# Half of a token mix moved into a feed-forward stage, and layer 1's pieces spread over the stages ahead of them

## The chip, the cores and the metric

The kernel runs on the 8 cores of one Trainium2 chip, each core on one sequence of the batch (2048 tokens of 1024 values), with no exchange between cores. The time is the device time in microseconds (us) of the slowest core. A core has TensorE (PE), VectorE (DVE), ScalarE (ACT), GpSimd (POOL) and SyncE (SP, which here issues most DMAs). Each runs its own list of instructions in order, and they wait for each other through semaphores.

## What is computed

```python
xn = layernorm(x)
# layer 0: recurrence over a token-shift mix, gated by a ternary feed-forward
xs = cat(xn[1024:], xn[:1024]) * g + xn * (1 - g)        # g = sigmoid(gates)
z  = layernorm(xs) * ln_w + ln_b
wkv = exp(-exp(tf) * (z @ key.T)) * (z @ value.T)        # N = 64
st[t] = st[t-1] * exp(td) + wkv[t]
h = gelu(xn @ tern(W1).T + b1)                           # 4096 wide
x = x + (st @ ow.T) * silu(h @ tern(W2).T + b2)
# layer 1
xn = layernorm(x);  q = round(xn * 127 / max|xn|)        # per token
dt = clip(softplus(q @ tern(W_dt).T ...), .001, 1);  b, c = clip(q @ tern(W_x).T ...)
h[t] = exp(dt*A) * h[t-1] + dt * b     (by prefix products)
out = x + h * tanh(c) * silu(xn @ tern(W_ffn).T)
```

`tern(w)` is w divided by the mean of its absolute values, rounded and clipped to -1, 0, 1: the whole matrix must be there and summed before its first block can be made.

## The kernel before, in words

The 2048 tokens are 4 groups of 512. Layer 0's result of group 0 needs its states only, but group a's mix needs group a+2's tokens, and the states run through the groups in order.

**First norm and mix.** 16 tiles of 128 tokens are loaded, normalised (`stat`, `nmr` on VectorE, xtok on ScalarE, L914), transposed on TensorE (L380) and copied out (`evac`, L568). The mix then has 32 chunks n (4 groups a of 8 chunks c of 128 features): `mix_a` on POOL (L1139) writes one half to mixt, `mix_b` on VectorE (L612) makes xs, ScalarE squares it to sqx (L948), and TensorE adds three matmuls (L405 keys and values, L406 mean, L407 mean of squares) into PSUM banks 4 and 5 or 6 and 7. xs, sqx and mixt have two buffers each. Behind the eighth chunk of a group come the steps `post(a, 0..3)` on ScalarE and VectorE (L932 to L939, L643 to L657): inverse deviation, exponential, the scan, and the states in bf16; their tiles are at_msq to at_st. In the same loop ScalarE sums 12 pieces of w1 (`abs1`, L923) and VectorE four (L662); then `scale` makes w1's scale.

**The feed-forward stages.** FFN1(g) is 32 blocks p of 8 matmuls (L428) followed by a GELU (L968); FFN2(g) is 8 columns c of 32 matmuls (L442), in four parts r, so 32 steps p = 4c + r, with an epilogue per column (silu L989, output matmul L451, `ep` L714 and L716, cast L993). TensorE's order is FFN1(0), FFN1(1), FFN2(0), FFN2(1), then layer 1 of group 0 mixed with FFN1(2), FFN2(2), layer 1 of group 1 mixed with FFN1(3), FFN2(3), layer 1 of groups 2 and 3.

**Weights.** They come through 11 staging slots of 1024 columns. In FFN1(0) ScalarE makes w1 ternary (`tern1`, L955) two blocks ahead, VectorE clips it (L687) and sums w2 (L698). In FFN1(1) ScalarE runs, for every block p, the GELU and `tern(p)` (L961), and VectorE clips to w2q (`clip`, L694). `KEEP` blocks of w2 stay in their slots from the summing pass to the ternary pass. SP waits for a slot to come free before each load.

**Layer 1.** Between x1 of group g and its pieces stands norm 2 of the group, 32 numbered steps: transposes for statistics at 3 to 6 (L482), the inverse deviation at 7 (L1005), then for each of 4 token tiles at 9, 13, 17, 21: two normalised copies (L1023, L1027), the maximum (L789), a transpose back (L492), rounding (L1032, L805), a second transpose back, two copies out (L808, L813), and at 26 and 27 a row of scales (L499, L1038). Norms 0 to 2 run in the 32 steps of FFN2(g+1), norm 3 in the pieces of group 2. A piece of layer 1 (group g, column s, k = 8g + s) is 4 x 8 matmuls (L465) into banks 0 to 3; on VectorE `l1_evac`, `l1_rec_a`, `l1_rec_b` and, for the piece before, `l1_tail` (L724 to L765); on ScalarE exp and ln (L1051, L1052), exp (L1055), tanh and silu with a table load (L1058, L1061), an absolute value (L1064); on POOL a product and the adding DMA. In groups 0 and 1 a piece alternates with four blocks of FFN1(g+2).

The lines that the change moves around, on ScalarE, VectorE and TensorE:

```python
# ScalarE                         # VectorE                 # TensorE
for p in range(J):                for T in range(J):        for p in range(J):
    gelu(1, p)                        clip(T)                   ffn1(1, p)
    if p == 0:
        e.wait_ge(s_scd, 2)
    tern(p)
```

`gelu(g, p)` waits for s_f1 of its block, `clip(T)` for s_tw >= T + 1 (tern T), `ffn1(g, p)` for the GELU three blocks back.

Of the kernel before, what the change touches and what calls it, by code (L numbers as in the profile page):

```python
# [43 lines left out]
def build_core():  # L44
# [23 lines left out]
    with contextlib.ExitStack() as EX:  # L68
# [53 lines left out]
        AT = {n: at("at_" + n, YT + 2048 * i, [N, GW], F32) for i, n in  # L122
# [79 lines left out]
        KEEP = 11  # L202
        KL = 6
        TD = 20
        ORD_A2 = (8, 9, 10, 0, 1, 6, 2, 7, 3, 4, 5)
        ORD_T2 = (5, 8, 9, 10, 0, 1, 2, 3, 4)
        ORD_A1 = (9, 10, 0, 1, 2, 8, 3, 4, 5)
        SLOT = {}
        for i in range(J):
            SLOT["a2", i] = ORD_A2[i % 11]  # L210
        for T in range(KEEP, J):
            SLOT["t2", T] = ORD_T2[(T - KEEP) % 9]
        for i in range(32):
            SLOT["a1", i] = ORD_A1[(i + 1) % 9]
        for b in range(KL, 32):
            SLOT["t1", b] = ORD_A1[b % 6] if b < TD else (9, 10, 0, 1, 8)[(b - TD + 2) % 5]
# [41 lines left out]
        QS = (3, 0, 1, 0)  # L258


        @blk.sync
        def _(e):
# [15 lines left out]
            def free(key):  # L278
                pk, q = PREV[key] or (None, 0)
                k = SLOT[key]  # L280
                if pk is None:
                    if k < 2:
                        e.wait_ge(s_xt, 16)
                    elif k == 2:
                        e.wait_ge(s_ab1, 12)
                    elif k < 6:
                        e.wait_ge(s_stb, G)
                    elif k == 6:
                        e.wait_ge(s_tp, 16)
                    elif k == 7:  # L290
                        e.wait_ge(s_kvm, 32)
# [81 lines left out]
        def _(e):  # L373
            e.wait_ge(s_const, 80)
            for n in range(16):
# [13 lines left out]
                if n == 9:  # L389
# [4 lines left out]

            for n in range(32):
                a, c = n // DC, n % DC
                kb = 4 + 2 * (a % 2)
                if c == 0:
                    if a >= 2:
                        e.wait_ge(s_dp, 4 * (a - 1))  # L400
                    else:
                        e.wait_ge(s_d0, 2)
                st, sp = c == 0, c == DC - 1
                e.wait_ge(s_xs, n + 1)
                e.matmul(bank(kb), kvp[:, c * 128:(c + 1) * 128], xs[n % 2][:], start=st, stop=sp)  # L405
                e.matmul(bank(kb + 1)[0:N, :], oned[:], xs[n % 2][:], start=st, stop=sp)  # L406
                e.matmul(bank(kb + 1)[N:128, :], oned[:], sqx[n % 2][:], start=st, stop=sp)._wait_ge(s_sq, n + 1).then_inc(s_kvm, 1)  # L407
# [95 lines left out]
            def ln2_at(g, p):  # L503
                if 3 <= p < 7:
                    tr_stat(g, p - 3)
                if p >= 10 and (p - 10) % 4 == 0 and (p - 10) // 4 < TT:
                    tr_back(g, (p - 10) // 4, False)
                if p >= 13 and (p - 13) % 4 == 0 and (p - 13) // 4 < TT:
                    tr_back(g, (p - 13) // 4, True)
                if p == 26:  # L510
                    rho(g)
# [8 lines left out]
            e.wait_ge(s_dp, 4 * G)  # L520
            e.wait_ge(s_stb, G)
            e.wait_ge(s_ow, 1)
            for c in range(DC):
                if c >= 2:
# [3 lines left out]
            for g in range(1, G):  # L528
                for c in range(DC):
                    if c == 0:  # L530
                        omm(g - 1, 6) if g == 1 else None
                    if c == 0:
                        omm(g - 1, 7) if g == 1 else None
                    if c >= 2:
                        omm(g, c - 2)
                    for r in range(4):
                        if g == 1 and 4 * c + r == 2:
                            scale(scl[:, 2:5], 2)
                        ln2_at(g - 1, 4 * c + r)
# [20 lines left out]
        def _(e):  # L560
# [54 lines left out]
            for q in range(8):  # L615
                stat(2 * q)
                if q:
                    nmr(q - 1)
                stat(2 * q + 1)
                if q >= 2:  # L620
                    evac(2 * q - 4)
                    evac(2 * q - 3)
                if q == 4:
                    setup_a()
                if q == 5:
                    e.tensor_copy(owb[:], owf[:])._wait_ge(s_owin, 16).then_inc(s_ow, 1)
                if q == 6:
                    setup_b()
            nmr(7)
            mix_b(0)  # L630
            evac(12)
            mix_b(1)
            evac(13)
            evac(14)
            evac(15)
# [29 lines left out]
            for n in range(2, 32):  # L665
                a, c = n // DC, n % DC
                mix_b(n)
                if a and c in (1, 3, 5):
                    post(a - 1, (c - 1) // 2)
                if n in (6, 14, 22, 30):  # L670
                    abs1d(n // 8)
# [29 lines left out]
            for p in range(J):  # L701
                clip1(p)
                if p < 3:
                    post(G - 1, p)
# [514 lines left out]
```

## Time and profile before

| | us |
|---|---|
| runs, median (lowest to highest of 3) | 961.2 (958.9 to 963.71) |
| the profiled execution | 960.71 |
| its span, slowest core (8 cores 948.5 to 958.0) | 958.0 |
| busy: PE / DVE / ACT / POOL | 800.5 / 675.7 / 629.6 / 107.2 |
| chain that ended last, share: PE, ACT, DVE, issue, DMA | 41%, 20%, 18%, 10%, 8% |

The span is that of one core from its first to its last instruction. Busy times of engines overlap. The granted clock is 1.00 at 2.4 GHz and 0.50 at 1.2 GHz; a value between is the mean of a stretch with both.

### The profile page before, as it was taken

The page shows a single profiled execution, that of the slowest core. Times are in us where ns is not written, and L with a number is a line of the kernel's source. Part 1 is how long each engine was busy: PE and PEld are TensorE (multiplying, and loading weights), DVE is VectorE, ACT ScalarE, POOL GpSimd, SP SyncE. Part 2 cuts the span into 40 slices and gives each one's busy share as a digit, 9 for nine tenths or more (in the row PEclk, how much of TensorE's full clock was granted, in tenths as well). Part 3 has the DMA queues.
Part 4 walks back from the last instruction along what each step waited for, and adds up shares of the span by engine and source line. Part 5 has one row for each costly group of instructions (what it writes and reads, how often), then busy time and mean ns, then how long its engine had stood idle before and what let it go on. Part 6 is the DMA issues. An engine that isn't in the chain of part 4 may idle for free.

```text
span 958.0 us, 11482 instructions; the slowest of 8 cores (948.5 to 958.0 us)
## 1 busy us (share of the span) xinstructions
PE 800.5 (84%) x3798; PEld 361.3 (38%) x3798; DVE 675.7 (71%) x1098; ACT 629.6 (66%) x780; POOL 107.2 (11%) x102
## 2 busy tenths in 40 slices
PE   1576579999997999999979999999999854777861
PEld 1521134444443444443434544444444422333320
DVE  4877789744435674778865548888453888899996
ACT  3479689899444784888865447877452555756563
POOL 0033200000000000111110001211100121222222
PEclk9955579999999999999989999999999967799896
DMA  8998159289897686431130231111012101111222
GB/s 238 350 347 292 54 151 327 100 241 292 243 302 247 190 210 202 122 66 34 22 67 12 67 99 23 13 21 23 12 56 67 34 11 21 13 22 23 24 24 31
DMA packets 34553, 112.38 MB, mean 117 GB/s; under 512 B 4224, under 2 KB 4480, under 8 KB 33216
## 3 DMA queue, kind: packets, MB, share of 16 engines
q1 hardware_dynamic: 29600, 101.17, 33.8%
q0 software_dynamic: 4896, 10.49, 8.6%
q8 instruction: 31, 0.51, 0.2%
q14 instruction: 26, 0.21, 0.1%
HBM read 93.82 MB, written 17.83 MB: 117 GB/s over the span
## 4 chain that ended last, share of the span: by engine, by line
PE 41%; ACT 20%; DVE 18%; issue 10%; DMA 8%; SPq 2%; POOL 0%; DVEq 0%; ACTq 0%; POOLq 0%
PE ps L442 15%; PE ps L428 11%; PE ps L465 10%; ACT stage L961 5%; DMA outT<-xring 4%; ACT hqb L968 3%; DVE l_all L729 2%; DVE l_all L753 2%; PE ps L492 2%; DMA xtile<-x 2%; DVE l_all L761 2%; DMA stage<-l1p 2%; DVE l_all L747 1%; DVE l_all L724 1%; ACT L1058 1%
## 5 line engine op out<-in xcount | busy, mean ns | idle before, releaser
L465 PE MATMUL ps<-xslot,l1q 128*128 128x512 bf16 x1024 | 244.4, 400 | 25.1 <-ACT l_all L1061 24.9
L428 PE MATMUL ps<-xslot,w1q 128*128 128x512 bf16 x1024 | 228.2, 384 | 11.4 <-ACT hqa L968 4.1
L442 PE MATMUL ps<-hqb,w2q 128*128 128x512 bf16 x768 | 179.4, 385 | 7.3 <-ACT hqb L968 7.3
L465 PEld LDWEIGHTS ps<-xslot,l1q 128*128 128x128 fp8e4 x1024 | 103.3, 102 | 159.8 <-issue 54.0
L428 PEld LDWEIGHTS ps<-xslot,w1q 128*128 128x128 fp8e4 x1024 | 100.5, 99 | 136.5 <-issue 20.1
L1143 POOL TENSOR_TENSOR l_all<-l_all 128x512 f32<-128x512 f32 x32 | 52.4, 1638 | 588.3 <-ACT l_all L1061 561.3
L442 PEld LDWEIGHTS ps<-hqb,w2q 128*128 128x128 fp8e4 x768 | 72.8, 99 | 91.7 <-issue 17.4
L961 ACT ACTIVATE stage<-stage,scl 128x1024 int32<-128x1024 f32 x64 | 71.9, 1137 | 0.9 <-DVE scl L847 0.9
L698 DVE TENSOR_REDUCE absc<-stage 128x1 f32<-128x1024 f32 x48 | 57.8, 1211 | 13.4 <-DMA stage<-l1p 13.4
L1055 ACT ACTIVATE l_all<-l_all 128x512 f32<-128x512 f32 x32 | 20.2, 630 | 67.8 <-DVE l_all L735 67.8
L989 ACT ACTIVATE sgate<-ps,vp 128x512 f32<-128x512 f32 x32 | 21.9, 684 | 62.5 <-PE ps L442 61.5
L968 ACT ACTIVATE hqb<-ps,vp 128x512 bf16<-128x512 f32 x96 | 60.8, 688 | 1.5 <-PE ps L428 1.2
L442 PE MATMUL ps<-hqa,w2q 128*128 128x512 bf16 x256 | 56.5, 379 | 0.0
L1052 ACT ACTIVATE l_all<-l_all 128x512 f32<-128x512 f32 x32 | 20.2, 630 | 48.9 <-DVE l_all L730 48.9
L694 DVE TENSOR_SCALAR w2q<-stage 128x1024 fp8e4<-128x1024 int32 x32 | 22.2, 694 | 35.2 <-ACT stage L961 35.2
L1148 POOL DMA_DIRECT2D outT<-l_all x32 | 28.1, 878 | 165.7 <-DVE l_all L765 165.7
L380 PE MATMUL ps<-identb,xtok 128*128 128x128 bf16 x128 | 15.5, 296 | 32.9 <-ACT xtok L914 32.2
L1058 ACT ACT_TABLE_LOAD x32 | 41.1, 1283 | 0.6
L714 DVE TENSOR_TENSOR sgate<-ps,sgate 128x512 f32<-128x512 f32 x32 | 21.9, 685 | 26.6 <-PE ps L451 25.8
L716 DVE TENSOR_TENSOR xring<-sgate,xring 128x512 f32<-128x512 f32 x32 | 22.1, 692 | 25.6 <-DMA xring<-xT 24.7
L1051 ACT ACT_TABLE_LOAD x31 | 39.8, 1283 | 0.6
L694 DVE TENSOR_SCALAR l1q<-stage 128x1024 fp8e4<-128x1024 int32 x32 | 21.9, 686 | 25.3 <-ACT stage L961 25.3
(147 smaller groups left out, 1188.3 us busy)
## 6 DMA issues: line engine op xcount, KB each, us to landing
stage<-l1p SPq DMA_DIRECT2D x58, 512.0 KB, 6.8
stage<-w2p SPq DMA_DIRECT2D x53, 512.0 KB, 10.4
w1f<-w1p SPq DMA_DIRECT2D x8, 2048.0 KB, 38.7
xtile<-x SPq DMA_DIRECT2D x16, 512.0 KB, 15.9
xring<-xT SPq DMA_DIRECT2D x32, 256.0 KB, 4.7
outT<-xring SPq DMA_DIRECT2D x32, 256.0 KB, 2.5
outT<-l_all POOLq DMA_DIRECT2D x32, 256.0 KB, 4.7
xnspill<-xslot POOLq DMA_DIRECT2D x1, 1024.0 KB, 5.9
```

The lines of the kernel that those rows point to most:

```text
L428: m = e.matmul(bank(b), w1q[p][:, c * 128:(c + 1) * 128], X[g][:, c, :], start=(c == 0), stop=(c == DC - 1))
L442: m = e.matmul(bank(4 + c % 2), w2q[j][:, c * 128:(c + 1) * 128], hq(g)[j][:], start=(T == 0), stop=(T == J - 1))
L465: m = e.matmul(bank(w), l1q[4 * c + w][:, d * 128:(d + 1) * 128], src[:, d, :], start=(d == 0), stop=(d == DC - 1))
L694: e.tensor_scalar(dst[:], stg[SLOT[tern_src(T)]].bitcast(I32)[:], 1.0, -1.0, Alu.min, Alu.max, saturate=False)._wait_ge(s_tw, T + 1).then_ ...
L698: e.tensor_reduce(absc[:, col:col + 1], stg[SLOT[key]][:], AxX, Alu.add, apply_absolute_value=True)._wait_ge(s_S[SLOT[key]], CNT[key]).the ...
L716: e.tensor_add(xr[i % 3][:], sg[i % 2][:], xr[i % 3][:])._wait_ge(s_t, i + 1).then_inc(s_x1, 1)
L961: e.activation(stg[k].bitcast(I32)[:], stg[k][:], Act.Copy, scale=wrec[nm])._wait_ge(s_S[k], CNT[key]).then_inc(s_tw, 1)
L968: e.activation(hq(g)[p][:], bank(b), Act.Gelu, bias=b1v[:, p:p + 1])._wait_ge(s_f1, q + 1).then_inc(s_gelu, 1)
L1051: e.activation(L["z"], L["z"], Act.Exp, bias=bdt[:, s:s + 1])._wait_ge(s_z, k + 1).then_inc(s_ez, 1)
L1058: e.activation(cbuf[k % 2], cbuf[k % 2], Act.Tanh, bias=bx[:, 8 + s:9 + s])._wait_ge(s_ct, k + 1).then_inc(s_tanh, 1)
L1143: e.tensor_mul(L["gt"], L["h"], L["gt"])._wait_ge(s_gate, k + 1).then_inc(s_hg, 1)
L1148: e.dma_start(out=outT[c * 128:(c + 1) * 128, g * GW:(g + 1) * GW], in_=cbuf[k % 2], accum_op=Alu.add)._wait_ge(s_y, k + 1).then_inc(s_acc ...
```

## The change

Three things. (1) The mix runs in three places: chunks 0 to 7 inside the norm loop, 8 to 15 behind it with all the sums of w1, and 16 to 31 in FFN1(1), one behind each of the blocks MP = 11 to 26; there VectorE makes the square instead of ScalarE. post(0) and half of post(1) stand ahead of FFN1(0), post(2) and post(3) in FFN1(1). The tiles of post move to the place of staging slots 8 to 10, so that w2 is summed through 8 slots and made ternary through 6, and KEEP goes from 11 to 8. (2) Norm 2 of groups 1 to 3 takes its token tiles in steps of two instead of four. (3) Layer 1's pieces 0 to 3 of group 1 go into FFN2(2), pieces 0 to 5 of group 2 into FFN2(3); norm 2 of group 2 goes from FFN2(3) to the second half of FFN1(3), and norm 3 to the two pieces of group 2 that are left.

```diff
-        KEEP = 11
+        KEEP = 8
+        MP = 11
         for i in range(J):
-            SLOT["a2", i] = ORD_A2[i % 11]
+            SLOT["a2", i] = (0, 1, 6, 2, 7, 3, 4, 5)[i % 8]
         for T in range(KEEP, J):
-            SLOT["t2", T] = ORD_T2[(T - KEEP) % 9]
+            SLOT["t2", T] = (T - KEEP) % 6
+        LP = {1: {}, 2: {21: 0, 24: 1, 27: 2, 30: 3}, 3: {0: 0, 5: 1, 10: 2, 16: 3, 21: 4, 26: 5}}
+        N2STEP = [(3, 4), (5, 6), (7, 8)] + [(j + 6,) for j in range(3, 16)]
+        N3STEP = ((3, 4), (5, 6), (7, 8, 9, 10), (11, 12), (13, 14), tuple(range(15, 22)))
+        def pitch(g):
+            return 4 if g == 0 else 2
+        POSTP = {MP + 9: (2, 1), MP + 18: (3, 1)}
+        POSTQ = {MP + 8: (2, 0), MP + 9: (2, 2), MP + 17: (3, 0), MP + 18: (3, 2)}
+        MIXQ = ((), (), (), (), (), (0,), (1, 2, 3), (4, 5, 6), (7,), ())
...
             for i in range(9):
                 load("a1", i, l1p, l1_block(i))
+            e.wait_ge(s_kvm, 32)
...
             for p in range(J):
                 ffn1(1, p)
+                if MP <= p < MP + 2 * DC:
+                    kv(2 * DC + p - MP)
...
                     for r in range(4):
+                        if g < 3:
+                            ln2_at(g - 1, p)
+                        if p in LP[g]:
+                            for w in range(4):
+                                l1(g - 1, LP[g][p], w)
                         ffn2(g, c, r)
...
+                if g == 2:
+                    e.wait_ge(s_xback, 16)
+                    for c in range(4):
+                        for w in range(4):
+                            l1(1, 4 + c, w)
+                        for r in range(4):
+                            ffn1(3, 4 * c + r)
+                    for j in range(16):
+                        for q in N2STEP[j]:
+                            ln2_at(2, q)
+                        ffn1(3, 16 + j)
+            for s in range(2):
+                for w in range(4):
+                    l1(2, 6 + s, w)
+                for u in range(3):
+                    for q in N3STEP[3 * s + u]:
+                        ln2_at(3, q)
...
+            def sq_b(n):
+                e.tensor_mul(sqx[n % 2][:], xs[n % 2][:], xs[n % 2][:])._wait_ge(s_xs, n + 1).then_inc(s_sq, 1)
...
-            for T in range(J):
-                clip(T)
+            for p in range(J):
+                if p in POSTP:
+                    post(*POSTP[p])
+                if p >= 2:
+                    clip(p - 2)
+                if MP <= p < MP + 2 * DC:
+                    mix_b(2 * DC + p - MP)
+                    sq_b(2 * DC + p - MP)
+                if p in POSTQ:
+                    post(*POSTQ[p])
+            clip(30)
+            clip(31)
...
+            def l1_piece(k):
+                g, s = k // DC, k % DC
+                n = l1_evac(g, s)
+                if s or g == 3:
+                    l1_tail((k - 1) // DC, (k - 1) % DC)
+                n = l1_rec_a(g, s, n)
+                l1_rec_b(g, s, n)
...
+            for q in range(8):
+                norm1(q)
+                for n in MIXQ[q + 1]:
+                    sq(n)
+                if q >= 5:
+                    abs1(q - 5)
+            for n in range(DC, 2 * DC):
+                sq(n)
+                if n % 2 == 0:
+                    post(0, (n - DC) // 2)
+                abs1(n - 5)
+            post(1, 0)
+            abs1(11)
+            post(1, 1)
...
             for p in range(J):
                 gelu(1, p)
-                if p == 0:
+                if p == MP + 8:
+                    post(2, 0)
+                if p == MP + 17:
+                    post(3, 0)
+                if p == MP + 9:
+                    post(2, 1)
+                if p == MP + 18:
+                    post(3, 1)
+                if p == 2:
                     e.wait_ge(s_scd, 2)
-                tern(p)
+                if p >= 2:
+                    tern(p - 2)
...
                 if n == 8:
                     e.wait_ge(s_ev, 16)
+                if n == 16:
+                    e.wait_ge(s_td, KEEP)
```

## Rows read from the trace of the kernel before

**Rows 1.** The stages by window: length, busy (x instructions) by engine, clock, DMA.

```profile
48.00:120.00 72.00, 47.81 (x130) 12.97 (x130) 54.08 (x71) 56.84 (x80) 24.08 (x31) 0.50 0.68 231
...
184.60:239.90 55.30, 55.30 (x259) 25.10 (x258) 21.15 (x32) 53.88 (x63) 0.00 (x0) 1.00 0.79 238
...
494.60:563.00 68.40, 67.14 (x369) 32.03 (x370) 29.78 (x63) 27.20 (x32) 0.87 (x1) 0.97 0.17 47
...
563.00:675.40 112.40, 110.63 (x512) 49.98 (x513) 91.84 (x139) 85.36 (x107) 18.85 (x15) 1.00 0.18 29
...
675.40:741.70 66.30, 65.07 (x369) 31.45 (x370) 29.86 (x63) 27.18 (x32) 0.88 (x1) 1.00 0.17 49
...
741.70:846.70 105.00, 68.70 (x329) 32.19 (x330) 88.64 (x160) 59.99 (x69) 17.28 (x12) 0.79 0.13 18
...
846.70:958.00 111.30, 70.91 (x290) 29.11 (x287) 99.46 (x140) 64.63 (x77) 24.73 (x20) 0.85 0.22 26
```

**Rows 2.** Groups by line, 0 to 132 us: busy, mean ns, idle before.

```profile
L612 DVE SCALAR_TENSOR_TENSOR xs<-xslot,sm,mixt 128x512 bf16<-128x512 bf16 x32 | 26.8, 843 | 9.0 <-PE ps L407 8.3 <-POOL mixt L1139 0.6
...
L923 ACT ACTIVATE absdump<-w1f 128x2048 bf16<-128x2048 f32 x12 | 22.7, 1895 | 0.0
...
L407 PE MATMUL ps<-sqx,oned 128*64 128x512 bf16 x32 | 20.3, 634 | 9.9 <-ACT sqx L948 9.8
...
L934 ACT ACTIVATE at_rs<-at_rs,sm 64x512 f32<-64x512 f32 x4 | 2.8, 708 | 0.0
...
L968 ACT ACT_TABLE_LOAD x2 | 2.6, 1283 | 0.0
```

**Rows 3.** Timeline of the start: start us, us, engine, line.

```profile
51.62 2.37 ACT L914 ACTIVATE xtok<-xtile,rs 128x1024 bf16<-128x1024 f32 x2 [0.41 <-DVE rs L584]
...
118.16 3.23 ACT L955 ACTIVATE w1f<-w1f,scl 128x1024 int32<-128x1024 f32 x3 [0.38 <-DVE scl L678]
...
120.18 5.16 PE L428 MATMUL ps<-xslot,w1q 128*128 128x512 bf16 x16 [2.51 <-DVE w1q L687]
```

**Rows 4.** The stretch by window in which the loads stop.

```profile
94.00:96.00 2.00, 1.74 (x4) 0.36 (x4) 1.89 (x4) 2.00 (x2) 0.72 (x1) 0.50 0.04 14
```

**Rows 5.** Timeline of FFN1, group 0 and 1, on three engines.

```profile
132.00 52.68 PE L428 MATMUL ps<-xslot,w1q 128*128 128x512 bf16 x232 [4.14 <-ACT hqa L968]
...
135.61 0.69 ACT L968 ACTIVATE hqa<-ps,vp 128x512 bf16<-128x512 f32 x1 [2.62 <-PE ps L428]
...
184.66 55.41 PE L428 MATMUL ps<-xslot,w1q 128*128 128x512 bf16 x256
...
186.59 0.69 ACT L968 ACTIVATE hqb<-ps,vp 128x512 bf16<-128x512 f32 x1 [1.18 <-PE ps L428]
...
187.18 1.14 ACT L961 ACTIVATE stage<-stage,scl 128x1024 int32<-128x1024 f32 x1
...
188.34 0.69 DVE L694 TENSOR_SCALAR w2q<-stage 128x1024 fp8e4<-128x1024 int32 x1 [3.15 <-ACT stage L961]
```

**Rows 6.** The page's group of an f32 sum of two tiles.

```profile
L716 DVE TENSOR_TENSOR xring<-sgate,xring 128x512 f32<-128x512 f32 x32 | 22.1, 692 | 25.6 <-DMA xring<-xT 24.7
```

**Rows 7.** Timeline of VectorE, two pieces of group 3.

```profile
871.63 0.72 DVE L724 SCALAR_TENSOR_TENSOR l_all<-ps,scl,rhorow 128x512 f32<-128x512 f32 x1
...
882.33 0.72 DVE L724 SCALAR_TENSOR_TENSOR l_all<-ps,scl,rhorow 128x512 f32<-128x512 f32 x1
```

**Rows 8.** Timeline of TensorE, norm 1 in FFN2(2).

```profile
501.86 0.61 PE L482 MATMUL ps<-identb,xslot 128*128 128x128 bf16 x8
...
516.81 0.61 PE L492 MATMUL ps<-identb,xn1tok_a 128*128 128x128 bf16 x8 [0.49 <-ACT xn1tok_a L1027]
```

**Rows 9.** Timeline of norm 3, tile 0.

```profile
777.27 1.19 ACT L1023 ACTIVATE x1n_b<-ps,rs 128x1024 f32<-128x1024 bf16 x1
...
778.49 1.22 DVE L789 TENSOR_REDUCE amx<-x1n_b 128x1 f32<-128x1024 f32 x1 [1.19 <-ACT x1n_b L1023]
...
783.37 1.23 ACT L1032 ACTIVATE x1n_b<-x1n_b,sm,amx 128x1024 f32<-128x1024 f32 x1
```

More of the change, by code:

```diff
@@ L393, in _ @@
                     m.then_inc(s_su, 1)
[L395 to L407, printed above, removed]
+                if n % 2:
+                    for i in MIXQ[n // 2 + 2]:
+                        kv(i)
+            for n in range(DC, 2 * DC):
+                kv(n)
             def scale(cols, k):
@@ L529, in _ @@
                 for c in range(DC):
[L530 to L533, printed above, removed]
+                    if g == 1 and c == 0:
+                        omm(0, 6)
+                        omm(0, 7)
                     if c >= 2:
@@ L663, in abs1d @@
                     s_w1in[i // 2], 16).then_inc(s_ab1d, 1)
-            for n in range(2, 32):
-                a, c = n // DC, n % DC
-                mix_b(n)
[L668 to L671, printed above, removed]
+            for q in range(8):
+                stat(2 * q)
+                if q:
+                    nmr(q - 1)
+                stat(2 * q + 1)
+                if q >= 2:
+                    evac(2 * q - 4)
+                    evac(2 * q - 3)
+                if q == 4:
+                    setup_a()
+                if q == 5:
+                    setup_b()
+                    e.tensor_copy(owb[:], owf[:])._wait_ge(s_owin, 16).then_inc(s_ow, 1)
+                for n in MIXQ[q]:
+                    mix_b(n)
+            nmr(7)
+            evac(12)
+            evac(13)
+            mix_b(7)
+            evac(14)
+            evac(15)
+            for n in range(DC, 2 * DC):
+                mix_b(n)
+                if n in (9, 11, 13):
+                    post(0, (n - 9) // 2)
+                if n in (8, 10, 12):
+                    abs1d((n - 8) // 2)
+            post(1, 0)
+            abs1d(3)
+            post(1, 1)
             def scale(n, k, src, numel, eps, op1):
@@ L1118, in _ @@
[L1118 to L1120 removed]
+                if g == 1:
+                    for s in range(DC):
+                        if s:
+                            for p in range(4 * s - 4, 4 * s):
+                                gelu(2, p)
+                        l_dt(s, s)
+                        if s < 6:
+                            for b in range(TD + 2 * s, TD + 2 * s + 2):
+                                tern(J + b)
+                        l_al(s)
+                        l_gates(s, s)
+                        l_abs(s)
+                    for p in range(28, 32):
+                        gelu(2, p)
@@ new lines, in _ @@
+                if g == 2:
+                    for s in range(4, DC):
+                        if s > 4:
+                            for p in range(4 * s - 20, 4 * s - 16):
+                                gelu(3, p)
+                        l_piece(DC + s)
+                    for p in range(12, 16):
+                        gelu(3, p)
+                    for j in range(16):
+                        for q in N2STEP[j]:
+                            ln2_at(2, q)
+                        if j:
+                            gelu(3, 15 + j)
+                    gelu(3, 31)
```

259 lines of the change are left out of this document (134 added, 125 removed).

## The prediction

> **What bounds the kernel now.** I read the stages first [rows 1]: busy time, granted TensorE clock and idle time of each stretch. In FFN1(1) and in the three stages from 494.6 to 741.7 us TensorE is busy 298 of 302 us at clock 0.97 to 1.00: work put there is paid in full. Two stretches are different. From 48 to 120 us (first mix) TensorE, VectorE and ScalarE each leave 15 to 24 us of 72 idle and the clock is 0.50: a hand-over chain. In the last two stretches, 741.7 to 958 us, VectorE is busy 188 of 216 us and TensorE 140. So the change takes time from where TensorE is badly used and puts its work where TensorE is full. That can pay only if the moved work fits without a wait of its own.
>
> **Part 1, the start.** The mix has 32 chunks ahead of FFN1(0): a half on POOL, xs on VectorE (843 ns), a square on ScalarE, three matmuls; 12 sums of w1 on ScalarE (1895 ns each) run between them [rows 2]. Ternary w1 begins at 118.2 us, FFN1(0) at 120.2 [rows 3]. Now 8 chunks go into the norm loop and 8 behind it. ScalarE then has, from about 54 us, where its norm ends today [rows 3]: 12 sums x 1.9 and a little behind each, 24, 16 squares x 0.6 = 10, three norm steps held up by chunks, some 4, the seven small steps of post(0) and post(1), 5, a last VectorE step and the scale, 3. That is 100 us, so -18. The loads cannot set it much earlier: they stand still only from 94 us [rows 4], and sum and scale follow, so -24 is the best case. Behind 120.2 us, three FFN1 blocks took until 132.0 [rows 3, 5], partly because ScalarE swapped tables for post(3) between the first GELUs; one swap remains, -5. Sum -23 (bounds -15 and -28).
>
> **Part 2, FFN1(1).** Here the other 16 chunks go, one behind each of blocks 11 to 26. Added up by engine it looks cheap: per chunk three matmuls (0.65 us at full clock), 0.84 + 0.69 us of VectorE, and ScalarE gets ten small steps and four table loads for post(2) and post(3). But the order written out for the engines closes a ring. On TensorE kv(n) stands behind block p and ahead of block p+1. It needs xs(n) from mix_b, which on VectorE stands behind clip(p-2). That clip needs tern(p-2), which on ScalarE stands behind gelu(1,p). And gelu(1,p) needs block p. So nothing of block p+1 can start until all of this has been passed in series: three PSUM banks and the two-block lag of tern don't help, because tern(p-2) is issued behind gelu(p) all the same. The ring, from rows: block to GELU 1.93 us at full clock, 3.61 at half (132.00 to 135.61, 184.66 to 186.59) [rows 5]; GELU to tern 0.59; tern to clip 1.16 [rows 5]; clip 0.69 at most; mix_b 0.84; then the square, now a bf16 product on VectorE that the trace doesn't have. Its nearest row is the f32 sum of two tiles, 0.69 us [rows 6], and its lower end is 0.25, what is left of it if only its start-up counts; the first two matmuls of the chunk (about 0.5 and 0.6 at half clock) run under it. The third takes the last step, 0.63 at half clock [rows 2], half of that at full. Sum: 1.93+0.59+1.16+0.69+0.84+0.69+0.32 = 6.2, say 6.0 as starts overlap ends, at full clock; 3.61+0.59+1.16+0.69+0.84+0.69+0.63 = 8.2, say 8.0, at half.
>
> The Trainium skill, "VectorE: DVE Perf Modes" (The perf-mode tier table), says that a product of two bf16 tiles runs in the 2x mode, 1224 ns at 2048 elements; an estimate from that is 0.42 us at 512, which would take 4 us off 16 rounds at full clock and about 1 at half, where the matmuls cover it. No row here shows it.
>
> Which clock? TensorE works 2.3 us of a 6 us round at full speed, or 4.5 of 8 at half. The nearest row is the mix itself: the same matmuls, TensorE busy 48 of 72 us, a larger share, and the clock stays 0.50 [rows 1]. I take half: 16 x 8.0 = 128. Of post(2), one square, a table load (1.28), a logarithm and an exponential (0.7 each [rows 2]) fall into the ring: 3.3. Blocks 0 to 10 keep 1.73 us each (55.41 us for 256 matmuls [rows 5]): 19. Behind the ring are five blocks, the first at half clock, and post(3) with two swaps between the last GELUs, on which FFN2(0) waits: 3.6 + 4 x 1.73 + 5.8 = 16. The stage becomes 166 us instead of 55.3 [rows 1]: +111. At full clock 19+96+3+14 = 132: +77.
>
> The Trainium skill, "ScalarE: Activation LUTs" (Table sets: the hidden batching unit), gives some 2.7 us for a change of table; the rows have 1283 ns [rows 2] and decide. By 2.7 the three swaps on the path would cost 8.1 instead of 3.8, 4 us more.
>
> Loads: the w2 slots go from eleven to eight and from nine to six, but a longer round gives each load more time; SP's new wait for the last chunk lies 10 us ahead of FFN2(0). Both nothing (cover gone: one load's wait, a few us). KEEP 8 and POOL's wait for eight clips end before block 11: nothing. FFN2(0), FFN2(1) with norm 0 and the stage behind keep their order: nothing.
>
> **Part 3, groups 1 to 3.** A piece is 32 matmuls, 6.9 us of TensorE, and 10.7 us of VectorE (871.63 to 882.33) [rows 7]. *FFN2(2)* gets four pieces: +27.6, and 12.1 us between pieces against 10.7 of VectorE and 1.4 of the epilogue, so no slack; the last piece starts two blocks before the end, its ScalarE steps last about 13 us from its start, and silu 7, on which the last output matmul waits, stands behind them: +6. Sum +34. *FFN1(3)* drops four pieces (-27.6) and takes norm 2: 12 transposed tiles, 0.61 at most each [rows 8], and a row sum, 7; its first transposed tile needs statistics, a table, and two normalisations, some 14 us (501.86 to 516.81 now, with seven blocks between [rows 8]) while only four blocks (8.7) are ahead: +6; pieces slower by 0.6 as the tail now stands in the exp chain: +2. With what it saves at the hand-over, -13. *FFN2(3)* loses norm 2 (7) and gains six pieces (41.4): +35, with 15.5 us between pieces no wait. *The end*: two pieces and norm 3, then the eight pieces of group 3. VectorE has 2 x 10.7 + 21 = 42 us to do, but with no filler the tiles of norm 3 go round: normalise 2.3, maximum 1.9, round 1.2, subtract 0.6, transpose 0.5 to 1.0, copy 0.6 [rows 9], and each of them also stands behind a piece's steps. Walking it through I get 61 us up to the first piece of group 3, against 112 now, and 4 us more behind it: -49 on the 216.3 of rows 1. Bounds 42 (packed) and 68. Sum of part 3: +34-13+35-49 = +7 (-15 to +15).
>
> **The sum.** 958.0 - 23 + 111 + 7 = 1053. The profiled execution took 960.7 us for its span of 958.0, so 2.7 lie around it, and the median of the three runs is 0.5 above it: 1055 us.
>
> **The rivals.** *A, the ring turns at full clock*, wholly or half the time. For it: dense runs of TensorE get back to 1.00, and at half clock the ring has runs of 4 us. Against: 0.50 throughout the mix. It gives 958-23+77+7+3 = 1022; mixed, about 1037. *B, no ring, the time goes down*: if kv(n) found its xs ready, the stage would be set by the sums, TensorE 55.3 + 16 x 0.65 = 66 or ScalarE with twelve us more, 66 too: +11. Then 958-23+11+7+3 = 956, and with a packed end 937; I put it at 945. Its point is the place of mix_b(n) on VectorE: it decides for B only if mix_b(n) could be passed before gelu(1,p) ends. For it: the sums by engine, 55.3, 21 and 54 us busy [rows 1]. Against: the four waits above, each by program order. *C, the ring is there but the rest gives more back* (start -28, part 3 -15, full clock and short product): 958-28+70-15+3 = 988.
>
> **Chances.** Forecast (half clock) 0.5, A 0.32, C 0.1, B 0.06, something else 0.02. The 8 in 10 go from C's upper half to the forecast's own upper end: 1000 to 1075 (bounds of the start and of part 3, +20). 0.5%, 5 us, is about what a measurement of this kernel tells from no change. Faster 0.05, same 0.03, slower 0.92.
>
> **What would show it.** Right: FFN1 blocks of group 1 with kv between them start every 6 to 8 us in the middle of the stage, TensorE idle there on VectorE's square or xs, clock near 0.5, VectorE's clip always just behind a tern. The start of FFN1(0) near 102 us. FFN2(2) about 102 us long, with a wait at its last output matmul; the first piece of group 3 some 61 us behind FFN2(3). Wrong: if the stage takes under 80 us, the ring isn't there; if blocks come every 6 us, the clock is what I got wrong; if the end takes 45 us, the walk of norm 3 is.

## The result, and the profile after

| | us |
|---|---|
| before, median (lowest to highest of 4 runs) | 962.32 (958.9 to 963.71) |
| after, median (lowest to highest of 4 runs) | 1057.98 (1055.83 to 1058.86) |
| ratio, 95% interval | 1.0995 (1.096 to 1.1031) |
| span of the profiled execution | 1056.9 (before 958.0) |

The changed kernel is 10% slower. Here and below each ratio is against runs of the kernel before on the same chip. Some executions fall into a slower state of the chip, several per cent longer, which the ratios leave out and the medians in us below do not. The stages of the kernel after, by window (length, busy time and instructions of PE, PEld, DVE, ACT, POOL, then the granted clock, the DMA share and GB/s), answer to [rows 1]:

```profile
100.50:160.60 60.10, 58.70 (x259) 25.89 (x260) 57.04 (x67) 55.10 (x65) 0.00 (x0) 0.93 0.76 225
160.60:315.90 155.30, 99.16 (x307) 32.79 (x306) 41.79 (x68) 57.36 (x69) 14.01 (x17) 0.71 0.30 89
184.80:304.80 120.00, 67.15 (x168) 18.93 (x168) 31.37 (x52) 31.46 (x37) 12.49 (x15) 0.66 0.25 70
315.90:394.50 78.60, 62.41 (x265) 25.92 (x263) 32.15 (x37) 36.69 (x58) 0.00 (x0) 0.92 0.86 253
587.40:689.80 102.40, 95.77 (x497) 44.64 (x498) 69.58 (x124) 54.09 (x65) 9.87 (x8) 0.95 0.22 37
689.80:793.80 104.00, 94.28 (x489) 45.20 (x489) 68.62 (x125) 69.53 (x86) 10.73 (x9) 0.94 0.18 29
793.80:894.50 100.70, 100.04 (x458) 43.97 (x456) 70.22 (x108) 49.95 (x63) 13.97 (x11) 1.00 0.19 38
894.50:1056.90 162.40, 90.30 (x425) 42.29 (x424) 129.14 (x204) 83.88 (x97) 26.59 (x21) 0.79 0.17 24
```

The second row is FFN1(1), the stage with the 16 chunks. It took 55.3 us [rows 1] and takes 155.3, with TensorE busy for 99. The third row lies inside it, from the first chunk to the last, where every engine is idle for 40% of the time or more and the clock is 0.66. That one stage is as much as the whole loss; the rest nearly cancels:

| stretch | predicted | measured |
|---|---|---|
| up to the end of FFN1(0) | -23 | -24.1 |
| FFN1(1) | +111 | +100.1 |
| FFN2(0) | 0 | +14.4 |
| FFN2(1); layer 1 of group 0 with FFN1(2) | 0 | +0.3; +2.1 |
| FFN2(2) | +34 | +34.0 |
| layer 1 of group 1 with FFN1(3) | -13 | -8.4 |
| FFN2(3) | +35 | +34.4 |
| from there to the end | -49 | -53.9 |
| sum | +95 | +98.9 |

The profile page's groups of the kernel after show who waited for whom (busy, mean ns of one | idle before, releaser):

```profile
L1047 ACT ACTIVATE hqb<-ps,vp 128x512 bf16<-128x512 f32 x96 | 61.7, 688 | 105.6 <-PE ps L447 105.3
...
L737 DVE TENSOR_SCALAR w2q<-stage 128x1024 fp8e4<-128x1024 int32 x32 | 22.5, 704 | 106.9 <-ACT stage L1040 106.9
L399 PE MATMUL ps<-xs,kvp 128*128 128x512 bf16 x32 | 18.2, 570 | 73.3 <-DVE xs L651 72.9
```

Read them one below the other: the GELU waits for TensorE, the clip for ScalarE's tern, the chunk's matmul for VectorE's xs. Between 181 and 305 us lie 87, 82 and 56 us of these three waits. Three engines wait for each other by turns, which is a ring. One round of it, from the timeline of the kernel after (start us, us, engine, line; in brackets the idle time before and its releaser):

```profile
184.76 0.59 PE L399 MATMUL ps<-xs,kvp 128*128 128x512 bf16 x1 [3.29 <-DVE xs L651]
...
185.84 3.59 PE L447 MATMUL ps<-xslot,w1q 128*128 128x512 bf16 x8
...
189.47 0.69 ACT L1047 ACTIVATE hqb<-ps,vp 128x512 bf16<-128x512 f32 x1 [6.25 <-PE ps L447]
190.06 1.14 ACT L1040 ACTIVATE stage<-stage,scl 128x1024 int32<-128x1024 f32 x1
191.23 0.69 DVE L737 TENSOR_SCALAR w2q<-stage 128x1024 fp8e4<-128x1024 int32 x1 [6.16 <-ACT stage L1040]
191.84 0.75 DVE L651 SCALAR_TENSOR_TENSOR xs<-xslot,sm,mixt 128x512 bf16<-128x512 bf16 x1
...
192.62 0.42 DVE L655 TENSOR_TENSOR sqx<-xs 128x512 bf16<-128x512 bf16 x1
...
192.73 0.59 PE L399 MATMUL ps<-xs,kvp 128*128 128x512 bf16 x1 [3.29 <-DVE xs L651]
...
193.25 0.64 PE L400 MATMUL ps<-xs,oned 128*64 128x512 bf16 x1
...
193.25 0.63 PE L401 MATMUL ps<-sqx,oned 128*64 128x512 bf16 x1
...
193.82 0.61 PE L447 MATMUL ps<-xslot,w1q 128*128 128x512 bf16 x1
```

From start to start: block to GELU 3.63 us, GELU to tern 0.59, tern to clip 1.17, clip to xs 0.61, xs to chunk 0.89, chunk to next block 1.09: 7.98. No link of this chain lies beside another; only the square and POOL's half of a later chunk run beside it. The eight matmuls take 3.59 us, so TensorE is at 1.2 GHz; at 2.4 GHz they take 1.90 (first experiment below).

### The profile page after: what moved, and what is told of

Same layout as the page of the kernel before. It is cut to its first block, busy times and chain, and to the rows that moved or that the text cites. A ratio compares the mean times of both kernels' runs of the same rounds, so it can differ in the third digit from the quotient of the medians.

```text
span 1056.9 us, 11476 instructions; the slowest of 8 cores (1044.4 to 1056.9 us)
## 1 busy us (share of the span) xinstructions
PE 824.4 (78%) x3798; PEld 366.6 (35%) x3798; DVE 676.8 (64%) x1114; ACT 616.6 (58%) x761; POOL 106.7 (10%) x102
## 4 chain that ended last, share of the span: by engine, by line
PE 40%; ACT 20%; DVE 19%; issue 11%; DMA 9%; SPq 1%; POOL 0%; DVEq 0%; ACTq 0%; POOLq 0%
PE ps L447 13%; PE ps L461 13%; PE ps L484 8%; ACT stage L1040 4%; DMA stage<-l1p 3%; ACT hqb L1047 3%; DMA xring<-xT 2%; DMA outT<-xring 2%; ACT absdump L1000 2%; DVE l_all L806 2%; DVE l_all L814 2%; DVE xs L651 2%; ACT L1158 1%; DMA xtile<-x 1%; DVE l_all L782 1%
## 5 line engine op out<-in xcount | busy, mean ns | idle before, releaser
L447 PE MATMUL ps<-xslot,w1q 128*128 128x512 bf16 x1024 | 256.8, 413 | 11.8 <-ACT hqb L1047 7.9
L484 PE MATMUL ps<-xslot,l1q 128*128 128x512 bf16 x1024 | 237.6, 392 | 19.6 <-ACT l_all L1161 18.7
L447 PEld LDWEIGHTS ps<-xslot,w1q 128*128 128x128 fp8e4 x1024 | 104.2, 104 | 153.5 <-issue 55.0
L399 PE MATMUL ps<-xs,kvp 128*128 128x512 bf16 x32 | 18.2, 570 | 73.3 <-DVE xs L651 72.9
L461 PE MATMUL ps<-hqa,w2q 128*128 128x512 bf16 x256 | 60.4, 395 | 3.1 <-DVE w2q L737 3.1
L1268 POOL TENSOR_SCALAR mixt<-xslot,sm 128x512 f32<-128x512 bf16 x32 | 25.9, 815 | 263.2 <-DVE xs L651 116.5
L777 DVE SCALAR_TENSOR_TENSOR l_all<-ps,scl,rhorow 128x512 f32<-128x512 f32 x32 | 23.8, 742 | 42.4 <-PE ps L484 42.4
L769 DVE TENSOR_TENSOR xring<-sgate,xring 128x512 f32<-128x512 f32 x32 | 24.3, 760 | 36.1 <-DMA xring<-xT 35.3
L1158 ACT ACT_TABLE_LOAD x32 | 41.1, 1283 | 0.6
L1099 ACT ACTIVATE absdump<-stage 128x1024 bf16<-128x1024 f32 x16 | 16.9, 1056 | 40.4 <-DMA stage<-l1p 40.4
```

The source lines that it names most:

```text
L447: m = e.matmul(bank(b), w1q[p][:, c * 128:(c + 1) * 128], X[g][:, c, :], start=(c == 0), stop=(c == DC - 1))
L461: m = e.matmul(bank(4 + c % 2), w2q[j][:, c * 128:(c + 1) * 128], hq(g)[j][:], start=(T == 0), stop=(T == J - 1))
L484: m = e.matmul(bank(w), l1q[4 * c + w][:, d * 128:(d + 1) * 128], src[:, d, :], start=(d == 0), stop=(d == DC - 1))
L769: e.tensor_add(xr[i % 3][:], sg[i % 2][:], xr[i % 3][:])._wait_ge(s_t, i + 1).then_inc(s_x1, 1)
L777: e.scalar_tensor_tensor(L["z"], bank(0), wscl["dt"], rrow[g][:], Alu.mult, Alu.mult)._wait_ge(s_l1, 4 * k + 1).then_inc(s_z, 1)
L1158: e.activation(cbuf[k % 2], cbuf[k % 2], Act.Tanh, bias=bx[:, 8 + s:9 + s])._wait_ge(s_ct, k + 1).then_inc(s_tanh, 1)
```

## Experiments on the ring

**VectorE's order.** The edit puts xs and the square ahead of the clip:

```diff
-                if p >= 2:
-                    clip(p - 2)
                 if MP <= p < MP + 2 * DC:
                     mix_b(2 * DC + p - MP)
                     sq_b(2 * DC + p - MP)
+                if p >= 2:
+                    clip(p - 2)
```

> Changed kernel, but in FFN1(1) VectorE makes xs(n) and its square ahead of clip(p-2) instead of behind it. Ring theory: the chain then goes from the block before: block p-1, GELU (0.2 and 0.6), tern 1.16, clip 0.6, xs and square 1.25, last matmul 0.3, 4.1 us, with block p (1.73) under it, so two rounds cost 1.73 + 4.1 and one round 2.9 us instead of 7.97 at full clock (at most 4.6 at half). 16 x 5.05 = 81 us less: 977, between 972 and 1005. Rival, the amount: if the price is the sixteen chunks' work, the bf16 square on VectorE or the low clock as such, nothing changes, as all instructions are the same: 1058.

It took 987.84 us, 1.0284 (1.0264 to 1.0303) times the kernel before: 70 us of the loss are gone. That is inside the stated bounds and 11 us above the number. Some 7 of the 11 are known: the rounds that went away had taken 7.7 us on the average and not 8.0, and post(2) costs 6.8 us here (TensorE waits 5.67 us for xs and then runs one block at 1.2 GHz), where it cost 3.5 in the ring. TensorE from the timeline of this run:

```profile
191.22 0.38 PE L399 MATMUL ps<-xs,kvp 128*128 128x512 bf16 x1 [0.91 <-DVE xs L651]
...
191.93 1.90 PE L447 MATMUL ps<-xslot,w1q 128*128 128x512 bf16 x8
193.66 0.38 PE L399 MATMUL ps<-xs,kvp 128*128 128x512 bf16 x1
...
197.12 0.38 PE L399 MATMUL ps<-xs,kvp 128*128 128x512 bf16 x1 [0.91 <-DVE xs L651]
```

Two rounds take 5.90 us, 2.95 each as expected: what is left is a ring over two rounds, with one wait of 0.91 us in it. The clock is 1.00 from 187.7 to 210 us.

**ScalarE's order.** The same ring, cut at another engine: `tern(p - 2)` ahead of `gelu(1, p)` (its wait for the scale goes with it).

```diff
             for p in range(J):
+                if p >= 2:
+                    tern(p - 2)
                 gelu(1, p)
...
-                if p >= 2:
-                    tern(p - 2)
```

> Changed kernel, but in FFN1(1) ScalarE runs tern(p-2) ahead of gelu(1,p) instead of behind it; VectorE's order stays. Ring theory: this cuts another link of the same ring and also lets the chain start one block earlier, with the same 4.1 us over two rounds, so the same time as with xs ahead of the clip, 977 (972 to 1005), within 5 us of that kernel. If only VectorE's load mattered (the clip, xs and square in a row), this kernel would stay at 1058 while the other falls.

987.8 us, 1.0285 (1.0263 to 1.0307): the same to 0.1 us, and two rounds again take 5.90. A cost that goes when either of two lines on different engines is moved belongs to neither operation, only to the loop through both.

**Both.** The two edits at once.

> Both edits at once: the chain of 4.1 us lies over three rounds, which is less than TensorE's own three blocks and three chunks, so TensorE sets the round, 1.73 + 0.65 = 2.4 us: some 8 us below the kernels with one edit, 968 (962 to 980). If the ring were not what limits those, this would equal them.

976.54 us, 1.0165 (1.0143 to 1.0187). The rounds follow each other at 2.39 us and TensorE no longer waits. The window over ten of them, in this run (columns as above):

```profile
182.30:206.50 24.20, 21.68 (x99) 8.22 (x99) 17.02 (x27) 18.29 (x22) 9.26 (x9) 1.00 0.81 236
```

That is 8.5 us above the 968 expected, inside the bounds. FFN1(1) is 74.7 us long: 55.4 for the blocks, 16 x 0.65 for the chunks, and 8.5 for one wait at post(2), with a block and two chunks at 1.2 GHz beside it (the three rounds from 201.51 to 217.22 us take 15.7 instead of 3 x 2.39). VectorE and TensorE there, from the timeline of this run:

```profile
207.51 0.68 DVE L667 TENSOR_TENSOR at_kr<-ps,at_rs 64x512 f32<-64x512 f32 x1 [3.91 <-ACT at_rs L1012]
...
209.72 0.58 PE L399 MATMUL ps<-xs,kvp 128*128 128x512 bf16 x1 [5.67 <-DVE xs L651]
...
210.80 3.59 PE L447 MATMUL ps<-xslot,w1q 128*128 128x512 bf16 x8
```

**The clock.** The expected round at full clock was 6.0 us against 8.0 at half. Here TensorE gets eight matmuls more in each round, whose result nobody reads:

```diff
                 if MP <= p < MP + 2 * DC:
+                    for u in range(8):
+                        e.matmul(bank(3), kvp[:, 0:128], X[1][:, 0, :], start=True, stop=True)
                     kv(2 * DC + p - MP)
```

> The changed kernel with eight more matmuls on TensorE (128x512, into an unused bank, results not used) in each of the 16 rounds, behind the block and ahead of the chunk's three, where TensorE waits 3.29 us. They need 1.73 us at full clock and 3.45 at half. Theory 'the clock is low because TensorE stands still in each round': it goes to 1.00, a round takes 6.0 to 6.2 us instead of 8.0, and the time falls by 16 x 1.9 = 30, to 1028 (1022 to 1036). Rival 'the clock stays at 0.50 in this ring whatever fills the wait': a round takes 8.1 to 8.6 us and the time is 1059 to 1068.

It took 1029.95 us, 1.07 (1.0671 to 1.0729): with 128 matmuls more, the kernel is 28 us faster. TensorE in this run, and the window over the rounds:

```profile
198.48 0.38 PE L399 MATMUL ps<-xs,kvp 128*128 128x512 bf16 x1 [1.57 <-DVE xs L653]
...
199.18 1.90 PE L447 MATMUL ps<-xslot,w1q 128*128 128x512 bf16 x8
200.92 1.89 PE L541 MATMUL ps<-xslot,kvp 128*128 128x512 bf16 x8
204.38 0.38 PE L399 MATMUL ps<-xs,kvp 128*128 128x512 bf16 x1 [1.57 <-DVE xs L653]
```

```profile
180.80:239.00 58.20, 43.13 (x188) 17.48 (x189) 18.45 (x30) 20.58 (x25) 9.04 (x11) 1.00 0.38 116
```

A round takes 5.90 us, the clock is 1.00 up to post(2) (0.98 from 184 to 280 us), and FFN1(1) takes 127.0 us instead of 155.3. So 28 of its 100 us are the low clock. The other 72 are the ring at full clock, with the chunks' own 10 us of matmuls in them. The low clock came with TensorE's standing still for 3.29 us in each round, since only that was filled; 1.57 us of it are left and cost no clock. As a repair the filler is poor, since opening the ring gives more.

**post(2), spread out.** In the rows under "Both" VectorE waits 3.91 us for ScalarE's logarithm and exponential, and xs stands behind that. The edit, on the kernel with both engines reordered, moves VectorE's products behind the next chunk's work, and on ScalarE (not shown) the second exponential of post(2) a block later and the first two steps of post(3) a block earlier:

```diff
-        POSTP = {MP + 9: (2, 1), MP + 18: (3, 1)}
-        POSTQ = {MP + 8: (2, 0), MP + 9: (2, 2), MP + 17: (3, 0), MP + 18: (3, 2)}
+        POSTQ = {MP + 8: (2, 0), MP + 10: (2, 1), MP + 11: (2, 2), MP + 16: (3, 0), MP + 18: (3, 1), MP + 19: (3, 2)}
```

> The kernel with both engines reordered, and with the steps of post(2) and post(3) spread out: VectorE takes its two products one block later and behind that block's xs, square and clip instead of ahead of them, ScalarE the second exponential a block later. It tests the one wait of 5.7 us in which TensorE stands at the second chunk of group 3. Theory: VectorE's queue is stopped there by ScalarE's logarithm and exponential, and with the steps behind xs the wait goes: 970 to 971 against 976.5. Rival: the wait moves to another place (the table load holds the GELU), 974 to 977.

976.25 us, 1.0165 (1.0137 to 1.0193): nothing gained, and the forecast of 970 to 971 falls. ScalarE and TensorE from the timeline of this run:

```profile
203.98 1.28 ACT L1008 ACT_TABLE_LOAD   x1
...
207.72 1.28 ACT L1044 ACT_TABLE_LOAD   x1
...
209.72 1.28 ACT L1011 ACT_TABLE_LOAD   x1
...
210.67 0.38 PE L398 MATMUL ps<-xs,kvp 128*128 128x512 bf16 x1 [2.10 <-DVE xs L650]
...
212.88 1.28 ACT L1044 ACT_TABLE_LOAD   x1
...
216.47 0.38 PE L398 MATMUL ps<-xs,kvp 128*128 128x512 bf16 x1 [3.20 <-DVE xs L650]
217.35 3.37 PE L446 MATMUL ps<-xslot,w1q 128*128 128x512 bf16 x8
```

The wait of 3.91 us is gone, but the second exponential now stands behind another GELU, so ScalarE changes its table four times instead of twice. Its terns come late by that, VectorE's clips wait for them, and xs stands behind the clips and the steps of post: two waits of 2.10 and 3.20 us for one of 5.67. The rival had it, with the table load in it. These rows are of the slowest core. On six of the eight cores FFN1(1) did become 2 us shorter (72.5 us, against 74.2 to 74.8 on all eight of the run before), but FFN2(0) took 78.2 us in the median of the cores instead of 76.4, which gave it back.

## Experiments on FFN2(0) and on the two ends

FFN2(0) keeps its instructions and yet took 78.6 us instead of 64.2. In the kernel after, the first load of l1p is issued 2.0 us ahead of the stage and the first of xring 12.3 us into it; before, 11.1 us ahead and 4.6 us into it. SP's queue in the kernel after, and TensorE's waits in this stage:

```profile
313.94 14.19 SPq L325 DMA_DIRECT2D stage<-l1p  x9
328.22 2.20 SPq L334 DMA_DIRECT2D xring<-xT  x3
```

```profile
324.19 0.38 PE L461 MATMUL ps<-hqa,w2q 128*128 128x512 bf16 x1 [1.75 <-DVE w2q L737]
...
337.44 0.37 PE L470 MATMUL ps<-states,owb 64*128 64x512 bf16 x1 [2.20 <-ACT sgate L1089]
...
394.50 0.58 PE L470 MATMUL ps<-states,owb 64*128 64x512 bf16 x1 [8.49 <-ACT sgate L1089]
```

The wait that counts is the last. What that silu waited for, ScalarE and VectorE of the kernel after:

```profile
390.99 1.06 ACT L1099 ACTIVATE absdump<-stage 128x1024 bf16<-128x1024 f32 x1 [5.37 <-DMA stage<-l1p]
...
392.77 0.69 DVE L769 TENSOR_TENSOR xring<-sgate,xring 128x512 f32<-128x512 f32 x1 [7.00 <-DMA xring<-xT]
...
393.56 0.69 ACT L1089 ACTIVATE sgate<-ps,vp 128x512 f32<-128x512 f32 x1 [1.42 <-DVE xring L769]
```

It stands behind the sum of a late l1p block and then waits 1.42 us more for VectorE's sum with xring, which waits for an xring load; SP issued that one at 385.55 us, just behind two l1p loads. So the stage ends when the loads do, and the one that came last was an xring load.

How firm is the number? The eight cores of one run differ by 5 us in this stage: 60.0 to 64.8 before (median 62.0), 73.3 to 78.6 after (median 77.0). Five other runs that keep SP's order and a head start of 2.0 or 4.2 us have medians of 75.3 to 77.5. So below, medians of the cores stand beside the numbers of the slowest core, and differences under 2 us say little.

**The head start, away from the ring.** The kernel before, with one wait more:

```diff
+            e.wait_ge(s_td, 29)
             for i in range(9):
                 load("a1", i, l1p, l1_block(i))
```

> The kernel before the change with one wait more: SP issues the first load of l1p only when 29 blocks of w2 are clipped, at 237.4 us instead of 228.8, so 2.5 us ahead of FFN2(0) instead of 11. It tests the term of +14 us in FFN2(0) away from the ring. Theory 'the stage is set by what its DMAs move': from the first load to its end 20 MB go by at 250 to 276 GB/s, some 75 to 80 us, and a head start lost is paid in full: FFN2(0) takes 72 to 75 us instead of 64.2, the run 8 us more, 969 (966 to 973). Rival 'the loads have room': under 963.

965.05 us, 1.0049 (1.0033 to 1.0064), between the two. The first load is issued at 234.64 us, 2.4 us ahead of the stage instead of 11.1, and the stage takes 70.5 us up to its last output matmul instead of 64.2: 8.7 us of head start cost 6.3 in the stage (5.4 in the medians of the cores), and 4.7 in the run by the ratio. The theory holds in its direction, but "in full" was too much.

**The order of SP.** The changed kernel, with the wait for the last chunk and the three xring loads ahead of the nine loads of l1p.

> The changed kernel with one edit: SP issues its wait for the last chunk and the first three xring loads ahead of the nine loads of l1p, not behind them. Open is why FFN2(0) takes 78.6 us in the changed kernel against 64.2 before. Theory 'loads': the stage ends when the 32 loads of l1p, which need some 75 us from the first issue (228.8 to 304.0 before, 313.9 to 394.5 now), are through; then the xring loads only change places with others, and the time is 1055 to 1058, the stage 76 to 79 us. Theory 'order': the stage is long because the first xring loads are issued 12.3 us into it (before 4.6); then it falls by 8 to 14 us, to 1044 to 1050.

1054.77 us, 1.0967 (1.0938 to 1.0995), 3 us less, though the intervals overlap. The stage takes 75.5 us (median of the cores 75.3 instead of 77.0): just under the bounds of "loads", far from "order".

**The lag of two blocks.** In the changed kernel tern and clip stand two blocks behind the GELU, so the staging slots come free two blocks later. Here they catch up at blocks 13 and 15, in the kernel with both engines reordered (shown for clip; tern is changed alike):

```diff
+        TQ = {p: ((p - 2,) if p < 13 else (11, 12) if p == 13 else (13,) if p == 14 else (14, 15) if p == 15 else (p,)) for p in range(2, J)}
...
-                if p >= 2:
-                    clip(p - 2)
+                for T in TQ.get(p, ()):
+                    clip(T)
```

> The kernel with both engines reordered, and with the tern and the clip of FFN1(1) two blocks late only up to block 12; at blocks 13 and 15 one more is taken, so that behind block 15 tern(p) stands at block p. It tests the head start of the l1 loads: the slots of the last terns come free two blocks (4 to 5 us) earlier, and the first load of l1p goes from 231.9 to about 227.5. Theory 'loads': FFN2(0) ends 4 us earlier, 972 (970 to 974) against 976.5. Rival: FFN2(0) is set by something else, such as slots 8 to 10, which wait for the last states, and the time stays at 975 to 978.

973.57 us, 1.0109 (1.0082 to 1.0136): 3.0 us less in the medians and 5 by the ratios, where 4 were expected. The first load goes from 231.86 to 227.99 us, which is 8.8 us ahead of the stage instead of 4.2, and the stage from 78.2 to 74.4 (medians of the cores 76.4 and 72.4): about 4 us for 4.7 of head start.

So of the 14.4 us, 15 in the medians, a lost head start of 9 us explains 6 to 8 (by 5.4 for 8.7 and by 4 for 4.7) and SP's order 3 at most. The rest, some 4 to 8, stays open; the waits for the last clips at the head of the stage (1.75 us and twice 0.66) would be 3 us of it.

**Groups 1 to 3 alone**, with start, mix and FFN1(1) as before.

> The kernel before with parts 2 and 3 of the change alone (norm tiles in steps of two, layer 1's pieces in FFN2(2) and FFN2(3), norm 2 of group 2 in FFN1(3), norm 3 in two pieces); start, mix and FFN1(1) stay as before. My sum of the stages says they cost a little: measured stage by stage in the changed kernel +34.1, -8.4, +34.4, -53.9 = +6.2 us, so 968.5 against 962.3 (ratio 1.006, between 1.002 and 1.010). Rival: they gain by themselves and lose only by what the mix pushes into them (late loads, clock): 950 or less.

966.19 us, 1.0062 (1.0044 to 1.0079): as expected. The whole rearrangement of norm 2 and the pieces costs some 6 us, and takes no part in the 10%.

**The front alone**, with the ring open.

> The changed kernel's front with the ring opened on both engines (VectorE makes xs and the square ahead of the clip, ScalarE takes the tern ahead of the GELU), but with groups 1 to 3 as before the change. Theory 'parts add up': start -24, FFN1(1) 74.7 instead of 55.3 (+19.4), FFN2(0) 78.2 instead of 64.2 (+14), the rest unchanged: 961 + 9 = 970 (966 to 974), that is the run with both engines reordered less the 5.3 us that the edits in groups 1 to 3 cost alone. Rival 'they interact': with norm 2 and the pieces at their old places the late loads cost nothing further on, and the time is under 964; or the early norm had hidden something, and it is over 977.

973.68 us, 1.0118 (1.0094 to 1.0142), inside the first theory's bounds but 4 above its number. Against the run with both engines reordered it gives 2.9 us back by the medians and 4.5 by the ratios, the two being from different chips; with these intervals the 5.3 expected is neither confirmed nor refuted.

**The norm loop alone.**

> The kernel before the change with one piece of it alone: chunks 0 to 7 of the mix and three sums of w1 run inside the norm loop, as in the changed kernel, and chunks 8 to 31 stay ahead of FFN1(0); no chunk goes into FFN1(1). It tells how much of the 24 us won at the start comes from filling the norm loop and how much from moving 16 chunks away. Theory: the stretch behind the norm loop is a hand-over chain of 2 us per chunk, of which eight are gone, and the norm loop grows by some 4 to 6 us: FFN1(0) starts 6 to 12 us earlier, 951 (947 to 956). Rival: ScalarE's sums and squares, which stay the same in number, set the start, so it moves by 0 to 4 us: 957 to 961.

964.82 us, 1.0022 (1.0003 to 1.004): slower if anything. ScalarE, from the timeline of this run, to be set beside [rows 3]:

```profile
62.35 2.37 ACT L919 ACTIVATE xtok<-xtile,rs 128x1024 bf16<-128x1024 f32 x2 [0.41 <-DVE rs L590]
...
101.63 0.63 ACT L925 ACTIVATE sqx<-xs 128x512 bf16<-128x512 bf16 x1 [1.88 <-DVE xs L618]
...
118.15 0.63 ACT L925 ACTIVATE sqx<-xs 128x512 bf16<-128x512 bf16 x1 [2.23 <-DVE xs L618]
...
120.47 3.23 ACT L969 ACTIVATE w1f<-w1f,scl 128x1024 int32<-128x1024 f32 x3 [0.38 <-DVE scl L683]
```

The norm loop ends at 64.7 us instead of 54.0, and w1's ternary pass starts at 120.5 instead of 118.2. Eight chunks and three sums cost at least as much in the loop as they save behind it, which is further than the rival went, and its reason isn't confirmed either, since ScalarE still waits for xs behind the loop. What is shown: the eight chunks in the norm loop win nothing by themselves, so that the 24 us of the changed kernel come with the 16 chunks that it takes away.

**A candidate** from all the parts: the front with both reorderings, spread steps, catch-up and xring first; groups 1 to 3 as before.

> A candidate, not a test: the changed kernel's front with both engines reordered, the steps of post spread out, tern and clip caught up from block 13, and the first xring loads issued first; groups 1 to 3 as before the change. If the parts add up, 973.7 less 5.7 (post), 3 (catch-up) and 3 (xring) gives 962, against 961.1 for the kernel before; 959 to 966. FFN1(1) 66 to 69 us, FFN2(0) 70 to 73. Rival: the three overlap, since FFN2(0) is set by its DMAs, and an FFN1(1) that ends 5 us sooner only waits there: 966 to 969.

967.6 us, 1.0081 (1.0053 to 1.0109). The rival had it: FFN1(1) still takes 74.1 us, FFN2(0) 71.5. No version beat the kernel before. With the ring open, FFN1(1) pays 19 us and FFN2(0) 7 to 14, for the 24 won at the start.

## Why the prediction held, and where it did not

- **Start.** -24.1 against -23: FFN1(0) starts 19.65 us earlier (-18 said), and its first blocks give the rest (-5 said). The hold-up of the norm steps, some 4 us in the sum, is not visible: the loop ends 9.9 us later (63.9 against 54.0), about the 10.5 of the three sums and eight squares inside it.
- **The ring and its pieces.** Right, shown by the two cuts that each gave back 70 us and by the round of 7.98 us against 8.2 added up and 8.0 taken. The square was mis-sized at 0.69: it takes 0.42 us (192.62 above), hidden at half clock. The Trainium skill, "VectorE: DVE Perf Modes" (The perf-mode tier table), from which the estimate was 0.42, agrees with the trace.
- **The clock.** Half was the likelier, and mostly right: 8.0 us rounds, but in some a part of the block ran at 2.4 GHz, so that 15 rounds took 119.0 us with 3.5 of post(2) among them, 7.7 each without it, where 8.0 and 3.3 were summed. The block of the first round still ran at 2.4 GHz, 1.8 us less. Together 6 us of the 11 by which the stage was too dear. Rival A's round of 6.0 us is what the filler gave, 5.90, and its stage of 132 us came out at 127.0.
- **Behind the ring.** The step that failed: "post(3) with two swaps between the last GELUs, on which FFN2(0) waits", 16 us, by its term of 5.8 for that wait. The stage ends 11.1 us behind the ring, which is the five blocks (10.5) and hardly more; this is the other 5 us of the 11. FFN2(0) needs the GELUs of its own group, all done long before; those of group 1 matter only for FFN2(1). What the last terns did hold up came out in FFN2(0), as waits for clips.
- **Loads.** "Both nothing" failed, with +14.4 us in FFN2(0). I argued that a longer round gives each load more time, which is true of the w2 loads; but the loads that count are those of the next stage, whose head start hangs on slots that come free later. The xring loads stand behind nine of them on SP's queue. SP's wait for the last chunk costs nothing, as said: that chunk is through at 305 us, and SP comes to the wait at 328.
- **Table loads.** 1283 ns each, as in [rows 2]; the Trainium skill, "ScalarE: Activation LUTs" (Table sets: the hidden batching unit), has some 2.7 us for a change of table. The trace decides against it: at post(2) in the kernel after, the GELU ends at 252.67 us, the load starts at 252.68 and the logarithm at 253.98. The profile page's group:

```profile
L1158 ACT ACT_TABLE_LOAD x32 | 41.1, 1283 | 0.6
```

- **FFN2(2) and FFN2(3).** +34.0 and +34.4 against +34 and +35. The wait of 6 us at the last output matmul is there, first row below.
- **FFN1(3).** -8.4 against -13. The wait at norm 2's transposes is 6.08, as priced; two more, 1.75 and 1.89, I had not priced. TensorE's waits in these two stages, kernel after:

```profile
689.25 0.58 PE L470 MATMUL ps<-states,owb 64*128 64x512 bf16 x1 [6.14 <-ACT sgate L1089]
...
749.77 1.05 PE L501 MATMUL ps<-identb,xslot 128*128 128x128 bf16 x16 [1.75 <-ACT l_all L1161]
752.72 1.89 PE L447 MATMUL ps<-xslot,w1q 128*128 128x512 bf16 x8 [1.89 <-ACT hqb L1047]
766.75 1.01 PE L511 MATMUL ps<-identb,xn1tok_a 128*128 128x128 bf16 x8 [6.08 <-ACT xn1tok_a L1127]
```

- **The end.** 60.1 us up to the first piece of group 3 against 61; the "4 us more behind it" did not come (102.3 us, 2 less than before by the same split), so -53.9 against -49. The terms as they stand, 61 + 4 against 112, add up to -47, so this stage was 7 us off, not 5.

So the sum came within 3 us (1055 against 1058; its last step, 1053 + 2.7 + 0.5, is 1056) for partly compensating reasons: FFN1(1) 11 us and the end 5 us too dear, FFN2(0) 14 us and FFN1(3) 5 us too cheap. The ring was foreseen; that nearness was luck.

## What to carry to other kernels

Before work is put into a loop that three engines share, walk one round through the engines' written order and ask whether any step can start before the last one of the round before: the sums by engine (here 66 us) say nothing if it can't (here 155). Here either of two links, cut alone, gave back 70 of the 100 us, so look for the cheapest reordering, and count the clock that the waits cost as well as the waits. And if a loop frees buffers, ask what the next stage wanted them for and how early.

## What the runs showed of the hardware

- Added matmuls can shorten a kernel: 128 of them, 1.9 us per round, raised the granted clock of the ring from 0.66 to 0.98 and took 28 us off. They took the standing still of TensorE from 3.29 us per round to 1.57.
- A single wait of 5.67 us in a stretch that was at 1.00 is followed by one block of eight matmuls at 1.2 GHz (3.59 us instead of 1.90) and by slow chunks on both sides of it, in the run with both engines reordered; the three rounds cost 8.5 us more than three others, not 5.7.
- ScalarE's change between the tables of the GELU and of the logarithm cost 1.3 us from the end of the one to the start of the other.
- The two matmuls of 64 output columns each (L400 and L401) start together, at 193.25 us, and the next matmul starts 0.57 us behind them, where one alone (L399) has 0.52 to the next start: as a pair they take about the time of one.
